# A transformer block with a top-2 mixture of experts: the first sparse expert takes the last chunk's tokens densely, and six dense blocks run inside the block loop

## Chip, cores and metric

One core of one Trainium2 chip. The time is microseconds of device time for one execution of the whole program; lower is better. The kernel before has a median of 142.83 us over 3 runs (141.09 to 143.65).

## What is computed

The input x has 4 sequences of 512 tokens of 128 features (2048 tokens). The first half of the reference normalises x, passes it through a gated two-matrix network whose weights decay from chunk to chunk of 64 tokens, and adds the result to x. The second half is a mixture of experts with 8 experts, two per token and a capacity of 640 slots per expert:

```python
x = x + attn(layernorm(x), w0, w1, w2)       # silu(x@a0) * (x@a2) @ a1, 8 chunks in order, weights scaled by 1 - LR*loss
xf = layernorm(x).reshape(2048, 128)
probs = softmax(xf @ router_w + router_b)
topk_p, topk_i = top_k(probs, 2); topk_p /= topk_p.sum(-1)
# rank of each assignment within its expert; kept while rank < cap = 640
buf[slot] = xf[token]                                        # 8 experts x 640 slots
h  = gelu(einsum('ecd,edf->ecf', buf, w1) + b1)              # D = 128, F = 256
eo = einsum('ecf,efd->ecd', h, w2) + b2
out[token] += eo[slot] * weight
x = x + out
```

## The kernel before, in words

The kernel is written engine by engine: each of the five engines (TensorE "pe", VectorE "dve", ScalarE "act", GpSimd "pool", SyncE "sp") has its own straight program, and the order on each engine is the order in which the program is written. Engines meet only through semaphores. Nothing reorders work; an instruction whose wait is not met holds everything behind it on its engine.

**Stage 1, the chunks.** Eight chunks (NC = 8) of 256 tokens (NM = 2 tiles of 128 rows) pass through the first network. Each chunk's router result is found two chunks later. For each chunk GpSimd scatters the token rows to a table `slots` in memory, four indirect DMAs per chunk (two tiles by two choices), in `spread(c, ...)` at L475. The slot number is computed by `position` on TensorE and `place` on VectorE.

**Stage 2, expert 0 densely.** Expert 0 is not gathered: all tokens go through it, chunk by chunk (`dense_up` L1143, `dense_gelu` L641, `dense_down` L1153, `dense_bias` L883), and `dense_add` (L935) adds the result to the residual `x1_all`, times a gate that is zero for tokens that did not choose expert 0. In TensorE's program this follows the last chunk. VectorE also computes here, once, the overflow flag (L876, L878), the late slots that are used only on overflow (L899 to L913), and `dense_gate` (L918 to L927).

**Stage 3, the block loop.** The other seven experts (SPARSE = 7) have five blocks (NJ = 5) of 128 slots each, 35 blocks. Per block TensorE transposes the rows (`turn_block` L1198), multiplies up (`up_block`, 4 matmuls, L1208) and down (`down_block`, 4 matmuls, L1217); ScalarE does two gelus (L663); VectorE copies the transposed rows (`take_block` L946), adds the bias (L961) and multiplies by the token's weight (L964); GpSimd scatters the result rows to a table `chosen` by one indirect DMA per block (`send`, L539). TensorE transposes two blocks ahead and multiplies up one block ahead. `by_expert` runs experts 0 and 1 and the last written out, and the four between in a hardware loop of two passes. At an expert's first block VectorE also reads the meta data of the new rows (`read_meta` L951 to L955) and, from the third expert on, waits until the scatters of the expert two before have landed (`result_sent`).

SyncE loads the slots of the first sparse expert (L377, L378) after its waits on `dispatched`, which GpSimd signals after its last `spread`, and on all scatters of `spread` having landed (L367). It stores the residual to memory (`store_x1` L386) between the slot loads of experts 2 to 5, and reads it back in another order as `x1_own` (L393).

**Stage 4, the end.** `take_lower` and `take_upper` (L291, L298) read `chosen` back in four pieces each, VectorE adds the lower pieces to `x1_own` (L996) and the upper ones to that (L1001), and four stores write the output.

Of the kernel before, what the change touches and what calls it, by code (L numbers as in the profile page):

```python
# [18 lines left out]
ALU = mybir.AluOpType  # L19
# [8 lines left out]
P = 128  # L28
# [3 lines left out]
TOP = 2  # L32
# [6 lines left out]
def block_kernel(nc, x, w0, w1, w2, router_w, router_b, we1, be1, we2, be2, out):  # L39
# [17 lines left out]
    BEGUN = 2  # L57

# [8 lines left out]
    with ExitStack() as ctx:  # L67
# [22 lines left out]
        base_row = sb("base_row", [1, NM, E], BF16)  # L90
        minus_half = sb("minus_half", [P, NC * NM])
# [68 lines left out]
        dense_w1 = sb("dense_w1", [P, EF])  # L160
        dense_w2 = sb("dense_w2", [P, NEF, P])
# [6 lines left out]
        dense_gate = sb("dense_gate", [P, NC, NM])  # L168
        we1_sb = sb("we1_sb", [P, 2, EF])
# [63 lines left out]
        count_ready, most_ready, overflow_ready = sem("count_ready"), sem("most_ready"), sem("overflow_ready")  # L233
        after_step, after_ready, rank_ready = sem("after_step"), sem("after_ready"), sem("rank_ready")
# [20 lines left out]

        def by_expert(step):

            def run(eng, n):
                step(0, 0, 0)
                step(1, 1, 0)  # L260
                with eng.Fori(0, (n - 3) // 2) as i:
                    step(2 * i + 2, 0, i + 1)
                    step(2 * i + 3, 1, i + 1)
                step(n - 1, 0, n // 2)
            return run


        def first(e):
            return isinstance(e, int) and e == 0

        def last_expert(e):
            return isinstance(e, int) and e == SPARSE - 1

        def pairs_before(e):

            return not (isinstance(e, int) and e < 2)
# [28 lines left out]

        block = ctx.enter_context(nc.Block())
# [3 lines left out]
        def _(sp):  # L310
# [3 lines left out]
            for h in range(2):  # L314
                part = slice(h * CHUNK, (h + 1) * CHUNK)
                sp.dma_start(x_all[part, 0, :, :],
                             x[h::2, 0:CHUNK, :].rearrange("m s d -> s m d")).then_inc(x_first, 16)
# [24 lines left out]
            def load_expert(e, q):  # L342
                sp.dma_start(we1_sb[:, q], we1[bass.ds(e + 1, 1)].rearrange("o d f -> (o d) f")).then_inc(we_loaded[q], 16)
                sp.dma_start(we2_sb[:, q], we2[bass.ds(e + 1, 1)].rearrange("o (f p) d -> p (o f) d", p=P))\
                    .then_inc(we_loaded[q], 16)

            sp.dma_start(dense_w1[:, :], we1[0]).then_inc(dense_w, 16)
            sp.dma_start(dense_w2[:, :, :], we2[0].rearrange("(f p) d -> p f d", p=P)).then_inc(dense_w, 16)
# [17 lines left out]
            for r in range(NR):  # L366
                sp.wait_ge(rows_sent[r], 16 * NM * TOP * (NC // NR))  # L367

            def load_slots(e, q, pairs):
                if pairs_before(e):  # L370
                    sp.wait_ge(xsT_in_psum, NJ * e - NJ)
                    sp.wait_ge(xs_read, 2 * e)
                rows_of = slots[bass.ds((e + 1) * T, CAP), :].rearrange("(p j) r -> p j r", j=NJ)
                begin = 0
                if first(e):
# [3 lines left out]
                if pairs_before(e):  # L379
                    sp.wait_ge(eo_in_psum, NJ * e - NJ)  # L380
                    load_expert(e, q)

            def store_x1(b):
# [4 lines left out]
            for e in range(SPARSE):  # L388
                load_slots(e, e % 2, e // 2)
                if e >= 2 and e - 2 < B:  # L390
                    store_x1(e - 2)
# [3 lines left out]

# [11 lines left out]
        def _(pool):  # L407
# [41 lines left out]
            stepped(pool.tensor_copy(base_row[:, :, :], expert_base[0:1, :, :]))  # L449
            stepped(pool.tensor_tensor(twice_id[:, :], expert_id[:, 0, :], expert_id[:, 0, :], ALU.add))  # L450
# [53 lines left out]
            spread(NC - 1, range(NM * TOP))  # L504
# [4 lines left out]
            with pool.If(flag > 0):  # L509
                for r in range(NR):  # L510
                    pool.wait_ge(rows_sent[r], 16 * NM * TOP * (NC // NR))
# [19 lines left out]
            pool.sem_inc(dispatched, 1)  # L531

            pool.wait_ge(chosen_zero, 16)

            def send(e, q, pairs):
                for j in range(NJ):
                    pool.wait_ge(result_ready, NJ * e + j + 1)
                    settle(pool, "pool")
                    pool.indirect_dma_start(  # L539
                        chosen, bass.IndirectOffsetOnAxis(ap=dst[:, q, j:j + 1], axis=0),  # L540
                        result[:, q, j, :], None, bounds_check=T * TOP - 1, oob_is_err=False)\
                        .then_inc(result_sent[q], 16)

            by_expert(send)(pool, SPARSE)
# [3 lines left out]
        def _(act):  # L548
            act.preload_act_table(ACT.Silu)
# [104 lines left out]
            for c in range(3, NC):  # L654
                dense_gelu(c)

            def experts(e, q, pairs):
                for j in range(NJ):
                    block = slice(j * P, (j + 1) * P)
                    for f in range(NEF):  # L660
# [614 lines left out]
```

## Time and profile before

| | |
|---|---|
| median of 3 runs | 142.83 us (141.09 to 143.65) |
| the profiled execution: its time, and its span from first to last instruction | 141.25 us, 139.6 us |
| TensorE matmul busy | 115.6 us (83%) |
| VectorE busy | 95.7 us (69%) |
| GpSimd busy | 84.1 us (60%) |
| ScalarE busy | 67.7 us (49%) |
| mean granted TensorE clock | 0.945 of full speed |

All times inside the trace are microseconds from the span's start. The 1.65 us between the profiled time and the span lie around the program. The stages lie at about 0 to 61 (chunks), 61 to 79 (dense expert 0), 79 to 126 (block loop) and 126 to 140 (end). A busy share over the whole span says little here, since each stage has another limit.

### The profile page before, as it was taken

The numbers are of one execution on the slowest core, as the hardware profiler recorded it, in microseconds if no ns is written. First come the engines' busy times: TensorE is split into PE (matmuls) and PEld (weight loads), VectorE is DVE, ScalarE is ACT, GpSimd is POOL, SyncE is SP. The second block draws the span as 40 slices with busy tenths as digits, with TensorE's granted clock in tenths as the row PEclk, the third lists the DMA queues.
The fourth block names the chain that finished last, engine by engine and source line by source line (L and its number), as shares of the span: only waits on it lengthen the run. The fifth ranks groups of instructions, "written<-read, shape, count | busy, mean of one in ns | idle before, by whom it ended". The sixth has DMA issues, their size and how long they took to land.

```text
span 139.6 us, 3184 instructions
## 1 busy us (share of the span) xinstructions
PE 115.6 (83%) x876; PEld 101.8 (73%) x878; DVE 95.7 (69%) x433; ACT 67.7 (49%) x199; POOL 84.1 (60%) x119
## 2 busy tenths in 40 slices
PE   6688799999999999999999998999998999380000
PEld 2277789898989989785889787899987999370000
DVE  0479798776868685856589758967777675544361
ACT  3063476958686673858524154464545556130000
POOL 5581745177676777677876007787778777778000
PEclk9999999999999999999999999999999999877555
DMA  1789999963131313033311523668587686138395
GB/s 33 217 217 317 398 242 312 420 247 123 41 116 41 121 39 136 19 136 120 137 61 39 138 79 112 172 167 201 177 193 208 170 222 224 51 79 294 122 313 193
DMA packets 16693, 23.20 MB, mean 166 GB/s; under 512 B 2288, under 2 KB 10250, under 8 KB 16550
## 3 DMA queue, kind: packets, MB, share of 16 engines
q1 hardware_dynamic: 13958, 18.00, 42.2%
q0 software_dynamic: 2144, 3.99, 8.6%
q10 hardware_dynamic: 576, 1.05, 2.2%
q8 instruction: 6, 0.10, 0.3%
q14 instruction: 9, 0.07, 0.2%
HBM read 9.98 MB, written 13.52 MB: 168 GB/s over the span
## 4 chain that ended last, share of the span: by engine, by line
PE 54%; DVE 18%; DMA 9%; issue 7%; POOL 4%; SPq 1%; ACT 1%; POOLq 1%; DVEq 1%
PE outp L1050 9%; PE gu L1208 8%; PE outp L1217 6%; PE gu L1153 5%; PE gu L1143 5%; DMA chosen<-result,dst 5%; DVE biased L961 3%; PE gu L1040 3%; PE gu L1042 3%; PE gu L1041 3%; PE outp L1079 3%; DMA picked<-chosen 3%; DVE xsT L946 2%; DVE prod L790 2%; DMA x_all<-in_L_attn_x_dram 2%
## 5 line engine op out<-in xcount | busy, mean ns | idle before, releaser
L539 POOL DMA_INDIRECT chosen<-result,dst x35 | 34.5, 987 | 18.4 <-issue 14.3
L475 POOL DMA_INDIRECT slots<-rows,slot_i x32 | 31.7, 991 | 12.2 <-issue 9.1
L663 ACT ACTIVATE hidden<-gu,b1T 128x128 f32<-128x128 f32 x70 | 22.2, 365 | 24.7 <-PE gu L1208 24.4
L1208 PE MATMUL gu<-xsT,we_sb 128*128 128x128 f32 x140 | 23.9, 296 | 3.9 <-DVE xsT L946 3.6
L1208 PEld LDWEIGHTS gu<-xsT,we_sb 128*128 128x128 f32 x140 | 19.1, 198 | 7.0 <-DVE xsT L946 6.0
L1217 PE MATMUL outp<-we_sb,hidden 128*128 128x128 f32 x140 | 22.3, 285 | 0.1
L1217 PEld LDWEIGHTS outp<-we_sb,hidden 128*128 128x128 f32 x140 | 19.2, 199 | 0.6 <-ACT hidden L663 0.3
L1040 PE MATMUL gu<-xnT_high,w_high 128*128 128x256 f32 x56 | 17.4, 311 | 0.0
L961 DVE TENSOR_TENSOR biased<-outp,b_sb 128x128 f32<-128x128 f32 x35 | 10.1, 289 | 8.8 <-PE outp L1217 8.0
L1050 PE MATMUL outp<-w_sb,prod 128*128 128x128 f32 x128 | 16.1, 279 | 0.0
L1041 PE MATMUL gu<-xnT_rest,w_high 128*128 128x256 f32 x56 | 15.8, 283 | 0.0
L1042 PE MATMUL gu<-xnT_high,w_rest 128*128 128x256 f32 x56 | 15.8, 281 | 0.0
L1050 PEld LDWEIGHTS outp<-w_sb,prod 128*128 128x128 f32 x128 | 14.9, 192 | 0.0
L567 ACT ACTIVATE gated<-gu,s_cur 128x512 f32<-128x512 f32 x16 | 10.4, 687 | 7.1 <-DVE s_cur L826 5.4
L964 DVE TENSOR_TENSOR result<-biased,wgt 128x128 f32<-128x128 f32 x35 | 10.3, 294 | 1.2
L946 DVE COPY xsT<-turned 128x128 f32<-128x128 f32 x35 | 9.9, 284 | 1.4 <-PE turned L1198 1.0
L790 DVE TENSOR_TENSOR prod<-gated,gu 128x512 f32<-128x512 f32 x16 | 10.8, 681 | 0.0
L1041 PEld LDWEIGHTS gu<-xnT_rest,w_high 128*128 128x128 f32 x56 | 10.7, 192 | 0.0
L1042 PEld LDWEIGHTS gu<-xnT_high,w_rest 128*128 128x128 f32 x56 | 10.7, 191 | 0.0
L1040 PEld LDWEIGHTS gu<-xnT_high,w_high 128*128 128x128 f32 x56 | 10.7, 190 | 0.0
L1198 PE MATMUL turned<-ident,xs 128*128 128x128 f32 x35 | 9.4, 274 | 0.0
L641 ACT ACTIVATE dense_hidden<-gu,b1T 128x256 f32<-128x256 f32 x16 | 6.6, 470 | 5.5 <-PE gu L1143 5.4
(145 smaller groups left out, 208.3 us busy)
## 6 DMA issues: line engine op xcount, KB each, us to landing
slots<-blank SPq DMA_DIRECT2D x1, 2640.0 KB, 9.8
rows_kept<-rows SPq DMA_DIRECT2D x8, 264.0 KB, 2.4
chosen<-zeros SPq DMA_DIRECT2D x1, 2048.0 KB, 11.2
xs<-slots SPq DMA_DIRECT2D x6, 330.0 KB
we_sb<-in_L_ffn_w_dram SPq DMA_DIRECT2D x14, 128.0 KB
picked<-chosen SPq DMA_DIRECT2D x6, 256.0 KB, 3.8
x_rows<-x_all SPq DMA_DIRECT2D x4, 256.0 KB
x_own<-x_rows SPq DMA_DIRECT2D x1, 1024.0 KB, 6.8
```

What stands on the lines that cost most here:

```text
L475: pool.indirect_dma_start(slots, bass.IndirectOffsetOnAxis(ap=slot_i[:, c, n:n + 1], axis=0), rows[:, c % NR, n // TOP, n % TOP, :], None, ...
L539: pool.indirect_dma_start(chosen, bass.IndirectOffsetOnAxis(ap=dst[:, q, j:j + 1], axis=0), result[:, q, j, :], None, bounds_check=T * TOP ...
L663: act.activation(hidden[:, f, block], hid_ps[:, NEF * ((q + j) % 2) + f, 0:P], ACT.Gelu, bias=b1T[:, bass.ds(NEF * (e + 1) + f, 1)]).then_ ...
L790: dve.tensor_tensor(prod[:, 2 * n:2 * n + 2, :], gated[:, 2 * n:2 * n + 2, :], gu[:, 1, 2 * n:2 * n + 2, :], ALU.mult).then_inc(prod_ready, 1)
L946: dve.tensor_copy(xsT[:, j * P:(j + 1) * P], xsT_ps[:, (q + j) % 2, 0:P]).then_inc(xsT_ready, 1)
L961: dve.tensor_tensor(biased[:, j:j + 1, :], eo_ps[:, (q + j) % 2, 0:P].rearrange("p (o d) -> p o d", o=1), b2_sb[:, bass.ds(e + 1, 1)], ALU ...
L1040: pe.matmul(gu[:, a, f, :], w_high[:, a, part], xnT_high[:, c, :], start=True, stop=False)
L1041: pe.matmul(gu[:, a, f, :], w_high[:, a, part], xnT_rest[:, c, :], start=False, stop=False)
L1042: mm = pe.matmul(gu[:, a, f, :], w_rest[:, a, part], xnT_high[:, c, :], start=False, stop=True)
L1050: mm = pe.matmul(out_ps[:, m, :], prod[:, f, m * P:(m + 1) * P], w1_sb[:, f, :], start=(f == 0), stop=(f == NF - 1))
L1208: pe.matmul(hid_ps[:, NEF * ((q + j) % 2) + f, 0:P], we1_sb[:, q, f * P:(f + 1) * P], xsT[:, j * P:(j + 1) * P], start=True, stop=True).th ...
L1217: mm = pe.matmul(eo_ps[:, (q + j) % 2, 0:P], hidden[:, f, j * P:(j + 1) * P], we2_sb[:, q, f, :], start=(f == 0), stop=(f == NEF - 1))
```

## The change

- The list `DENSE` names six dense blocks of 128 tokens: expert 0 on the two tiles of chunks 6 and 7, and the first sparse expert (expert 1 of the reference) on the two tiles of chunk 7. The list `BLOCKS` puts them between the 35 slot blocks, ahead of slot blocks 6, 10, 14, 18, 22 and 26; the loop has 41 entries. The dense stage ahead of the loop keeps chunks 0 to 5 (`PRE` = 6).
- Chunk 7's rows for expert 1 are sent to no slot (`base_last` holds a number out of bounds for it). So SyncE loads expert 1's slots once chunks 0 to 6 are scattered, and GpSimd scatters chunk 7 after it has signalled `dispatched`. Expert 2's slots wait for that scatter.
- On overflow chunk 7's rows are all pushed out of bounds (`push`) and the late path scatters them; the flag is computed ahead of `place(NC - 1)`. Five small operations on VectorE compute `last_gate`, expert 1's gate for chunk 7.
- Expert 0's additions to chunks 0 and 1 stay ahead of the loop, eight others run in blocks 1 to 8 of it, and the six of the dense blocks in their places. All stores of `x1_rows` now follow the last slot load and the last addition (`ADDS` = 18).
- The hardware loops are gone: all experts are written out, with constants in place of register arithmetic.
- The second half of the first load of x is issued by ScalarE instead of SyncE. Expert 1's weights are loaded once more beside expert 0's. GpSimd makes `base_last` with two more steps among its constants.

```diff
+    PRE = NC - 2
+    ADDED_LATER = 2
+    DENSE = [(0, c, m) for c in range(PRE, NC) for m in range(NM)] + [(1, NC - 1, m) for m in range(NM)]
+    BLOCKS, at = [], {}
+    for b in range(SPARSE * NJ):
+        if b >= NJ + 1 and (b - NJ - 1) % 4 == 0 and (b - NJ - 1) // 4 < len(DENSE):
+            BLOCKS.append((None, DENSE[(b - NJ - 1) // 4]))
+        at[b] = len(BLOCKS)
+        BLOCKS.append((b, None))
+    ADDS = NC * NM + NM
...
+            stepped(pool.tensor_copy(base_last[:, :, :], expert_base[0:1, :, :]))
+            stepped(pool.memset(base_last[:, :, 1:2], NOWHERE))
...
             spread(NC - 2, range(NM * TOP))
-            spread(NC - 1, range(NM * TOP))
...
             pool.sem_inc(dispatched, 1)
+            spread(NC - 1, range(NM * TOP))
...
             sp.wait_ge(dispatched, 1)
             for r in range(NR):
-                sp.wait_ge(rows_sent[r], 16 * NM * TOP * (NC // NR))
+                sp.wait_ge(rows_sent[r], 16 * NM * TOP * (NC // NR - (r == NR - 1)))
...
+                if e == 1:
+                    sp.wait_ge(rows_sent[NR - 1], 16 * NM * TOP * (NC // NR))
...
+            for e in range(SPARSE):
+                load_slots(e)
+
+            sp.wait_ge(dense_added, ADDS)
+            for b in range(B):
                 part = slice((b % 2) * CHUNK, (b % 2 + 1) * CHUNK)
-                sp.wait_ge(dense_added, NC * NM)
                 sp.dma_start(token_rows(x1_rows, b), x1_all[part, :, b // 2, :]).then_inc(x1_stored, 16)
...
+            load_first(act, 1)
...
+            def flag_overflow():
+                dve.wait_ge(count_ready, 1)
+                dve.tensor_reduce(most[:, :], count_ps, AX.X, ALU.max).then_inc(most_ready, 1)
+                dve.wait_ge(most_ready, 1)
+                dve.tensor_scalar(push[:, :], most[:, :], CAP + 0.5, NOWHERE, ALU.is_gt, ALU.mult).then_inc(push_ready, 1)
+                dve.tensor_scalar(overflow[:, :], most[:, :], CAP + 0.5, None, ALU.is_gt).then_inc(overflow_ready, 1)
+                dve.tensor_scalar(keep[:, :], most[:, :], CAP + 0.5, None, ALU.is_lt).then_inc(keep_ready, 1)
...
             count_picks(NC - 1)
+            flag_overflow()
             place(NC - 1)
...
+            for c in range(2, PRE):
+                dense_bias(c)
+                if c >= PRE - ADDED_LATER:
+                    for m in range(NM):
+                        dense_add(c - PRE + ADDED_LATER, m)
...
+            for i in range(NB):
+                b, dense = BLOCKS[i]
...
+                finish(i)
+                if b and 0 < b <= NM * (PRE - ADDED_LATER):
+                    dense_add(ADDED_LATER + (b - 1) // NM, (b - 1) % NM)
...
-            for c in range(2, NC):
+            for c in range(2, PRE):
                 dense_down(c)
-                if c + 3 < NC:
+                if c + 3 < PRE:
                     dense_up(c + 3)
...
+            for i in range(NB):
+                if i == 0:
+                    up_block(1)
+                if i + 2 < NB and BLOCKS[i + 2][0] is not None:
+                    turn_block(BLOCKS[i + 2][0])
+                if 0 < i < NB - 1:
+                    up_block(i + 1)
+                down_block(i)
```

## Rows read from the trace of the kernel before

**Rows 1.** Timeline of GpSimd: start us, us, engine line op [idle before <- releaser]

```profile
70.14 0.97 POOL L475 DMA_INDIRECT slots<-rows,slot_i  x1 [0.30 <-issue]
...
75.23 0.98 POOL L475 DMA_INDIRECT slots<-rows,slot_i  x1 [0.30 <-issue]
...
84.10 1.00 POOL L539 DMA_INDIRECT chosen<-result,dst  x1 [7.89 <-issue]
...
90.66 0.97 POOL L539 DMA_INDIRECT chosen<-result,dst  x1 [0.42 <-DVE result L964]
...
127.80 1.31 POOL L539 DMA_INDIRECT chosen<-result,dst  x1 [0.30 <-issue]
```

**Rows 2.** Timeline of SyncE's DMA queue, the first slot load and the residual's return

```profile
77.63 0.33 SPq L377 DMA_DIRECT2D xs<-slots  x1
...
111.99 0.47 SPq L393 DMA_DIRECT2D x_own<-x_rows  x1
```

**Rows 3.** DMA issues: tensors, queue, KB each, median us to landing

```profile
rows_kept<-rows SPq DMA_DIRECT2D x8, 264.0 KB, 2.4
...
x_own<-x_rows SPq DMA_DIRECT2D x1, 1024.0 KB, 6.8
...
xs<-slots SPq DMA_DIRECT2D x1, 132.0 KB, 2.1
```

**Rows 4.** Timeline of TensorE and VectorE in the dense stage, 69 to 81

```profile
69.30 0.15 DVE L876 TENSOR_REDUCE most<-turned 128x1 f32<-128x8 f32 x1
...
71.27 0.29 DVE L899 SCALAR_TENSOR_TENSOR over_l<-outp,nowhere 128x128 f32<-128x128 f32 x1 [0.35 <-PE outp L1183]
...
72.91 1.05 PE L1153 MATMUL gu<-dense_w,dense_hidden 128*128 128x128 f32 x8
...
73.19 0.18 DVE L918 TENSOR_TENSOR either<-pick_all 128x16 f32<-128x16 f32 x1
...
74.02 0.41 DVE L883 TENSOR_TENSOR dense_biased<-gu,b_sb 128x256 f32<-128x256 f32 x1
...
76.42 2.84 PE L1153 MATMUL gu<-dense_w,dense_hidden 128*128 128x128 f32 x24
...
77.51 0.42 DVE L883 TENSOR_TENSOR dense_biased<-gu,b_sb 128x256 f32<-128x256 f32 x1 [0.81 <-PE gu L1153]
...
80.17 0.49 DVE L946 COPY xsT<-turned 128x128 f32<-128x128 f32 x2
```

**Rows 5.** Timeline of VectorE in the block loop: results of blocks 0, 6 and 26

```profile
82.96 0.29 DVE L964 TENSOR_TENSOR result<-biased,wgt 128x128 f32<-128x128 f32 x1
...
90.24 0.29 DVE L964 TENSOR_TENSOR result<-biased,wgt 128x128 f32<-128x128 f32 x1
...
113.56 0.29 DVE L964 TENSOR_TENSOR result<-biased,wgt 128x128 f32<-128x128 f32 x1
```

**Rows 6.** The chain that ended last, inside the block loop: start us, us, what

```profile
97.12 0.45 PE gu L1208 x4
...
98.01 0.11 PE turned L1198
...
99.50 0.40 issue
```

**Rows 7.** TensorE's longest wait in the loop, and a window behind it (PEclk column 1.00 is full)

```profile
120.94 1.22 PE L1208 MATMUL gu<-xsT,we_sb 128*128 128x128 f32 x4 [2.19 <-DVE xsT L946]
...
121.00:121.50 0.50, 0.50 (x2) 0.50 (x3) 0.47 (x3) 0.00 (x0) 0.20 (x2) 0.50 0.00 0
```

**Rows 8.** Timeline of VectorE at the end: lower pieces, first upper piece

```profile
127.58 2.75 DVE L996 TENSOR_TENSOR based_on<-picked,x_own 128x512 f32<-128x512 f32 x4 [1.80 <-DMA picked<-chosen]
...
133.13 0.69 DVE L1001 TENSOR_TENSOR final<-based_on,picked 128x512 f32<-128x512 f32 x1 [2.81 <-DMA picked<-chosen]
```

**Rows 9.** The chain that ended last, at the start

```profile
0.90 0.75 SPq L316
...
8.31 0.20 POOL base_row L449
```

More of the change, by code:

```diff
@@ L168, in block_kernel @@
         dense_gate = sb("dense_gate", [P, NC, NM])
+        last_either = sb("last_either", [P, NM])
+        last_differ = sb("last_differ", [P, NM])
+        last_tilted = sb("last_tilted", [P, NM])
+        last_ungated = sb("last_ungated", [P, NM])
+        last_gate = sb("last_gate", [P, NM])
+        push = sb("push", [P, 1])
+        keep = sb("keep", [P, 1])
+        slot_f = sb("slot_f", [P, NM * TOP])
         we1_sb = sb("we1_sb", [P, 2, EF])
@@ L312, in token_rows @@
                 return t[b].rearrange("(c s) d -> s c d", s=CHUNK)
[L314 to L317, printed above, removed]
+            load_first(sp, 0)
             sp.dma_start(w0_sb[:, :], w0).then_inc(w_up, 16)
@@ L988, in _, with finish @@
-            dve.wait_ge(xs_begun, 16)
-            for j in range(BEGUN):
-                take_block(0, 0, j)
-            by_expert(expert)(dve, SPARSE)
+            def finish(i):
+                b, dense = BLOCKS[i]
+                k = dense[0] if dense else b // NJ + 1
+                dve.wait_ge(eo_in_psum, i + 1)
+                dve.tensor_tensor(biased[:, i % NJ, :], eo_ps[:, i % 2, 0:P], b2_sb[:, k, :], ALU.add).then_inc(biased_ready, 1)
+                dve.wait_ge(biased_ready, i + 1)
+                if dense:
+                    gate = dense_gate[:, dense[1], dense[2]:dense[2] + 1] if k == 0 else last_gate[:, dense[2]:dense[2] + 1]
+                    if k == 1:
+                        dve.wait_ge(dense_added, ADDS - NM)
+                    gated_add(dense[1], dense[2], biased[:, i % NJ, :], gate)
+                    return
+                e, j = divmod(b, NJ)
+                dve.tensor_tensor(result[:, e % 2, j, :], biased[:, i % NJ, :], wgt[:, e % 2, j:j + 1].to_broadcast([P, P]),
+                                  ALU.mult).then_inc(result_ready, 1)
@@ L1211, in down_block @@
-            def down_block(e, q, j):
-                pe.wait_ge(hid_ready, NEF * (NJ * e + j) + NEF)
-                if not (first(e) and j < 2):
-                    pe.wait_ge(biased_ready, NJ * e + j - 1)
+                if b == BEGUN:
+                    pe.wait_ge(xs_loaded[0], 16)
+                if e > 0 and j == 0:
+                    pe.wait_ge(xs_loaded[e % 2], 16 * (e // 2) + 16)
+                if b >= 2:
+                    pe.wait_ge(xsT_ready, b - 1)
+                pe.transpose(xsT_ps[:, b % 2, 0:P], xs[:, e % 2, j, 0:P], ident[:, :]).then_inc(xsT_in_psum, 1)
@@ L1218, in down_block @@
                                    start=(f == 0), stop=(f == NEF - 1))
                 mm.then_inc(eo_in_psum, 1)
-            def expert(e, q, pairs):
-                def ahead(step, j, by):
-                    if j + by < NJ:
-                        step(e, q, pairs, j + by)
-                    elif not last_expert(e):
-                        step(e + 1, 1 - q, pairs + q, j + by - NJ)
-                for j in range(NJ):
-                    if first(e) and j == 0:
-                        ahead(up_block, j, 1)
-                        ahead(turn_block, j, 2)
-                    else:
-                        ahead(turn_block, j, 2)
-                        ahead(up_block, j, 1)
-                    down_block(e, q, j)
```

245 lines of the change are left out of this document (121 added, 124 removed).

## The prediction

> **What bounds the kernel now.** I read the timeline of GpSimd first, because the busy shares hide it: GpSimd is busy 60% of the span, but its two runs of indirect DMAs are dense. The scatters of the dispatch end with the one at 75.23; then GpSimd is idle for 7.89 us; then 35 scatters of results run from 84.10 to 127.80 [rows 1]. (127.80 - 84.10) / 34 = 1.285 us each, and one takes 0.97 us and the next follows 0.30 us later even when nothing is waited for. So in the block loop GpSimd is the bound almost from end to end, and the loop's end is its first scatter plus 34 x 1.285 = 43.7 us. The reader is to see that TensorE, busy nearly all the time there, has room: at the last expert VectorE and behind it TensorE wait 2.19 us for scatters to land [rows 7].
>
> Then I read what stands in the 7.89 us. SyncE's first slot load is at 77.63, 2.40 us after the last dispatch scatter (its landing), and the rows are there 2.1 us later [rows 2, 3], at 79.7. But at that time TensorE is still at the dense downs of chunks 5 to 7 (76.42 for 2.84 us), and VectorE, at its dense adds, comes to the first copy of the block loop only at 80.17 [rows 4]. So the slots were late by almost nothing: two causes end within half a microsecond of each other. Taking away the one alone gives nothing; the change takes away some of both.
>
> **The change, part by part.**
>
> *Slots earlier.* The last scatter of chunk 6 is at 70.14 [rows 1]; plus 2.40 and 2.1 the first slots are there at 74.7 instead of 79.7. Nobody can use them then (below), so this has 3 us and more of cover. Chunk 7's four scatters (5.1 us) run in the time in which GpSimd idled, to about 77 or 78, also if reading the flag and the branch cost it 1 us first. Expert 2's slots then land near 82 and are needed after block 3, past 85. Cost zero.
>
> *The dense stage.* TensorE loses two ups and two downs here. Its new limit is VectorE: down(4) waits for bias(2), which stood at 74.02, hidden behind ups that are gone. VectorE's chain in front of bias(2) grows. The flag goes ahead of place(7), with three operations more (push, keep, and the split reduce of `place`), spaced at 0.1 to 0.2 us as the one at 69.30 is long; part of it fills a wait for TensorE, so I take 0.33 of 0.5. The five operations of `last_gate` are the like of the five from 73.19 to 74.02: 0.8 us [rows 4]. Bias(2) then starts at 74.02 + 0.33 + 0.8 = 75.15, and down(4) at 75.15 + 0.41 + 0.07 = 75.63. A bias follows the start of its down by 1.09 us (76.42 to 77.51), so bias(4) is at 76.72. From 77.51 to 80.17 three chunks of bias and two adds take 0.89 us each; two of them end at 78.5. The first copy of the loop moves from 80.17 to 78.5: 1.7 us earlier, of the 5 us by which the slots come earlier.
>
> *The loop.* With the same start-up, block 0's result moves from 82.96 to 81.26 [rows 5]. If GpSimd stayed the bound it would end 1.7 us earlier at least (up to 2.4, since its first scatter came 1.14 us after the first result, against 0.42 later in the loop). But TensorE gets six blocks more. One slot block is 0.45 up (at 97.12), 0.44 down (from there to 98.01) and 0.11 transpose, 1.0 us, with no gap in it [rows 6]. A dense block has no transpose: 0.9 at least; up to 1.18 if it costs what an average block of the loop costs, (113.56 - 82.96) / 26. I take 0.93, the steady row being nearest: 6 x 0.93 = 5.6 us. Four dense adds more than before stand in the loop (0.24 us each, 0.89 less a bias of 0.42, halved); VectorE has three operations of 0.29 us [rows 5] in 1.0 us, so most hides: 0.2 us, bounds 0 and 1.0. The six dense blocks' own adds stand where a weight multiply stands in a slot block: nothing. Writing out the loops takes away gaps like the 0.40 us at 99.50, where VectorE comes to a new pass [rows 6]; three such boundaries lie ahead of block 26: -0.8, bounds -1.2 and, since written-out code could stop for its own fetching as that gap might be too, +0.5.
>
> Result 26, the first after the last dense block, was at 113.56 and comes at 113.56 - 1.7 + 5.6 + 0.2 - 0.8 = 116.9. Its scatter starts 0.42 us later (90.24 to 90.66 [rows 1, 5]), and the last one 8 x 1.285 = 10.3 us after that, since behind the last dense block GpSimd is again the slower: 127.6, against 127.80. GpSimd's own chain would end at 125.4 to 126.1, so it has waited some 2 us in between for results. That is where the gain goes: five blocks of TensorE (4 x 1.0 + 0.93 and a boundary's share, some 0.3, so 5.2) for four scatters (5.14), at six places, while the head start of 1.7 us is spent in a loop that was near balance already. Sum of the loop: -0.2 us (-2.4 at GpSimd's own bound; +1.5 with 1.18 for a dense block).
>
> *Waits that are new or moved.* The wait for scatters at the last expert (2.19 us) goes: result 30 now comes after these have landed. It cost nothing before, as GpSimd was behind anyway. Dense blocks of expert 1 wait for all earlier adds on the same engine: these are done in order, nothing.
>
> *The end.* The residual's way back was finished long ago (issued at 111.99 [rows 2], 6.8 us [rows 3], so 118.8) when VectorE began with the lower pieces at 127.58 [rows 8]. Now its four stores wait for the last dense addition, at about 116. Four issues of 0.5 to 0.7 [rows 2, 9] and a landing of 2.4 (a store of like size [rows 3]) give 121, x1_own is there at 121.3 + 6.8 = 128.1, or later, as the lower pieces are read at the same time. The lower adds need 2.75 us and the first upper one came at 133.13 [rows 8], so up to 130.3 this is hidden. SyncE's lower pieces stand behind its wait for the stores, but they need scatter 29, at 127.6 - 5 x 1.285 = 121, landed. The last scatters now share the DMA engines with one megabyte more: I take +0.3, bounds 0 and 1.5.
>
> *The start.* The second load of x is issued beside the first instead of behind it: one issue, 0.75 us [rows 9], less on the path to the first normalisation. But the path goes on through GpSimd's constants, which get two steps of 0.20 us and their waits [rows 9], some 0.5 us. Sum -0.1, bounds -0.7 and +0.5. The two weight loads more on SyncE's queue stand ahead of nothing due before 25 us.
>
> The Trainium skill weighs in here ("DMA: Bandwidth & Descriptors", section "Issuing engines are not separate DMA queues"): issuing from several engines at once saves only the sequencer's time, and all transfers share 16 engines. By that rule the gain at the start ends at the one issue, and it speaks against hoping for more; the row allows the same 0.75 us at most.
>
> *Sum.* -0.1 - 0.2 + 0.3 = 0.0 us. Against the profiled execution: span 139.6, time 141.2. The median of the runs is 1.6 us above that one's time, so I give 142.7 for the median, a shade under the 142.83 of before, since more of my bounds lie below than above in the loop.
>
> **The rivals.**
>
> 1. *GpSimd stays the bound.* The dense blocks vanish in TensorE's slack, VectorE catches up at the boundaries, and the loop ends by GpSimd's chain: -1.7 to -2.4 us, with the start 140.4. For it: the 2.19 us of waiting shows that TensorE had slack. Against it: that slack plus the head start is about 4 us, and six blocks are 5.6.
>
> 2. *The new gap in front of down(4) costs TensorE its clock* (the slower side). Between down(3), which ends near 73.9, and 75.6 TensorE now waits 1.7 us for VectorE. In the trace a wait of 2.19 us left the granted clock at 0.50, and four matmuls then took 1.22 us [rows 7]. 1.7 is less, but not by much. If the clock falls, downs 4 and 5 run at half speed: three downs take 2.84 us [rows 4], so two more times 0.9 are +1.8 us. TensorE now being the bound, nearly all of it reaches the end: 144.5. It decides from the point at which the clock falls before 75.6; at the end of the loop the same half clock cost nothing before.
>
> The Trainium skill says of this ("TensorE: Matmul & The Clock Gate", section "Part 1: The HAM clock gate") that the throttled state is the default and that activity releases it. By that rule any emptying of TensorE's program is a danger, and 144.5 would be the time; the row of the loop shows that it happens in this kernel.
>
> 3. *The residual comes back too late.* Stores wait until all dense additions are done. If they land slowly (twice the 2.4 us) and x1_own shares its way with the lower pieces (10 us instead of 6.8), it is there at 133, the first lower adds end 0.7 us later and the rest at 135.8, where the upper ones were to begin at 133.1 and follow the pieces, so the output is about 1.5 us late: 144.3.
>
> 4. *The change doesn't do what it says:* the block loop starts as late as before because VectorE's chain, not the slots, held it, and longer. Then the start gain of 1.7 is 0 to 0.7 and the sum is +1.0 to +1.7: 144.
>
> **How the numbers follow.** Forecast (balance, 141.5 to 143.7) 0.50; rival 1 0.20; rival 2 0.12; rival 3 0.08; rival 4 0.10. The likeliest gives 142.7. The range takes in rival 1 with its bound and the rivals of the slow side: 140.3 to 144.9. About 2% is what a measurement of this kernel tells from no change (before spans 1.8% in three runs): 139.97 and 145.69. Beyond the lower one lies only rival 1 with every bound in its favour, or luck of the runs: 0.13. Beyond the upper one two slow rivals must come together, or one with the loop's upper bound: 0.14. Within: 0.73.
>
> **What would show each step.** The first slot load near 72.6; the first copy of the loop near 78.5; a wait of TensorE of about 1.7 us ahead of down(4), with the granted clock there full; the first scatter near 82; scatters with waits for results in the middle of the loop and back to back in the last nine; the last one near 127.6 and no wait on `result_sent`; x1_own landed before 130.3. I am wrong if the scatters stay back to back throughout (rival 1), if a window behind 75 shows half clock (rival 2), if the lower adds wait for x1_own (rival 3), or if the first copy is at 79.5 or later (rival 4). Most open is the price of a dense block inside the loop.

## The result and the profile after

The changed kernel takes 144.89 us (median of 4 runs, 144.72 to 145.22) against 142.15 us for the kernel before (4 runs, 141.09 to 143.65): ratio 1.0221, 95% interval 1.0136 to 1.0306. The ratio leaves out the run of 143.65 us, which fell in a slower state of the chip, and so is larger than the ratio of the two medians. The changed kernel is slower, by 2.2% as best estimate; whether by less or more than 2% these runs don't settle. I had forecast no change, 142.7 us in 140.3 to 144.9. The time lies just inside the upper end of that range, but the kernel did change, and the forecast of no change failed. The profiled execution took 145.22 us with a span of 143.6; that of before 141.25 and 139.6. So 4.0 us of span are to be found.

The end of the chain first: start us, us, what, in the changed kernel.

```profile
128.60 5.54 DMA chosen<-result,dst
134.14 0.02 issue
134.16 0.32 SPq L298
...
135.75 3.98 DMA picked<-chosen
139.73 0.02 issue
139.75 0.69 DVE final L1038
```

The last scatter of results starts at 128.60, where it started at 127.80 [rows 1]: +0.8 us. From there to the first upper piece being asked for it takes 5.56 us. In the kernel before:

```profile
127.80 2.54 DMA chosen<-result,dst
130.36 0.32 SPq L298
```

That is 2.56 us, so +3.0. From there to the end it is 143.6 - 134.16 = 9.4 against 139.6 - 130.36 = 9.2: +0.2. The three make the 4.0 us. Three quarters of the loss lie in one wait: for a scatter of 64 KB to land, that is, until its semaphore tells that all its bytes are in memory.

What else is under way then is seen in SyncE's queue:

```profile
72.67 0.33 SPq L383 DMA_DIRECT2D xs<-slots  x1
...
116.42 3.04 SPq L395 DMA_DIRECT2D x_rows<-x_all  x4
124.36 0.33 SPq L397 DMA_DIRECT2D x_own<-x_rows  x1
125.02 0.80 SPq L291 DMA_DIRECT2D picked<-chosen  x2
134.16 2.01 SPq L298 DMA_DIRECT2D picked<-chosen  x4
```

The slots are loaded at 72.67, 5 us sooner, as the change means to. But the residual's stores are issued from 116.42, land 4.7 us each in the median, and the megabyte of x1_own is asked for at 124.36, just ahead of the lower pieces and 4.2 us ahead of the last scatter. Before, it was asked for at 111.99 [rows 2]. The windows show what that does to the 16 DMA engines; the last two columns are their busy share and GB/s. Before:

```profile
118.00:124.00 6.00, 3.81 (x21) 3.57 (x21) 2.64 (x11) 1.73 (x6) 4.48 (x6) 0.73 0.14 43
124.00:130.00 6.00, 1.13 (x8) 0.87 (x7) 3.43 (x8) 0.36 (x1) 4.20 (x4) 0.78 0.75 222
130.00:134.00 4.00, 0.00 (x0) 0.00 (x0) 1.02 (x2) 0.00 (x0) 0.00 (x0) 0.50 0.61 184
```

After:

```profile
118.00:124.00 6.00, 6.00 (x52) 5.74 (x51) 4.75 (x20) 3.62 (x12) 4.49 (x5) 1.00 0.89 209
124.00:130.00 6.00, 0.86 (x6) 0.52 (x4) 1.17 (x4) 0.14 (x1) 4.36 (x5) 0.72 0.81 236
130.00:134.00 4.00, 0.00 (x0) 0.00 (x0) 1.66 (x3) 0.00 (x0) 0.00 (x0) 0.50 0.73 251
```

A lull of six microseconds with 14% use has become one with 89%, and in the ten behind it the engines are busy for 81% and 73% instead of 75% and 61%.

What lands just ahead of the last scatter is seen at the four lower pieces (256 KB each, two asked for by SyncE and two by ScalarE). First before, then after: when ScalarE's two were asked for, and the time to landing of all four.

```profile
L291 ACTq DMA_DIRECT2D picked<-chosen x2: 350/403/456, 124.1 to 124.5; - x2
...
DMA to landing us min/median/max: 3.8/4.5/5.1
```

```profile
L291 ACTq DMA_DIRECT2D picked<-chosen x2: 367/411/455, 125.0 to 125.4; - x2
...
DMA to landing us min/median/max: 6.5/7.5/8.4
```

The last lower piece landed at 124.5 + 5.1 = 129.6 before and at 125.4 + 8.4 = 133.8 after; the last scatter was in 0.7 us later before (130.3) and 0.3 us later after (134.1). x1_own itself had landed at 129.2. So two megabytes, x1_own and the lower pieces behind it, were asked for ahead of the last scatter instead of one, and the scatter comes in right behind the last of them. All traces of this case show the same: the last scatter lands 0.2 to 0.7 us behind the last lower piece.

The dense stage, against [rows 4]: VectorE and TensorE.

```profile
75.19 0.74 DVE L898 TENSOR_TENSOR dense_biased<-gu,b_sb 128x256 f32<-128x256 f32 x2
...
75.75 2.02 PE L1191 MATMUL gu<-dense_w,dense_hidden 128*128 128x128 f32 x16 [1.49 <-DVE dense_biased L898]
76.92 0.42 DVE L898 TENSOR_TENSOR dense_biased<-gu,b_sb 128x256 f32<-128x256 f32 x1 [0.98 <-PE gu L1191]
...
78.68 0.48 DVE L979 COPY xsT<-turned 128x128 f32<-128x128 f32 x2
```

Bias(2) is at 75.19 (forecast 75.15), TensorE waits 1.49 us ahead of down(4), the first copy is at 78.68 (forecast 78.5). The granted clock stays full through that wait (the third column from the right):

```profile
74.00:76.00 2.00, 0.51 (x5) 0.35 (x4) 1.76 (x10) 0.25 (x1) 1.62 (x2) 1.00 0.71 214
```

The block loop, against [rows 1] and [rows 5]: results of blocks 0 and 26, and GpSimd's scatters where it waited, and the last.

```profile
81.36 0.29 DVE L1005 TENSOR_TENSOR result<-biased,wgt 128x128 f32<-128x128 f32 x1
```

```profile
117.22 0.29 DVE L1005 TENSOR_TENSOR result<-biased,wgt 128x128 f32<-128x128 f32 x1
```

```profile
82.49 1.01 POOL L543 DMA_INDIRECT chosen<-result,dst  x1 [6.17 <-DVE result L1005]
...
91.32 1.08 POOL L543 DMA_INDIRECT chosen<-result,dst  x1 [1.36 <-DVE result L1005]
...
97.30 0.97 POOL L543 DMA_INDIRECT chosen<-result,dst  x1 [1.02 <-DVE result L1005]
...
118.29 1.07 POOL L543 DMA_INDIRECT chosen<-result,dst  x1 [0.59 <-issue]
...
128.60 0.97 POOL L543 DMA_INDIRECT chosen<-result,dst  x1 [0.30 <-issue]
```

The scatters, back to back before, now stop ahead of the blocks behind a dense one (6, 10 and 26 are shown). The last eight follow back to back. The wait of 2.19 us at the last expert [rows 7] is gone, and gained nothing.

At the start, the changed kernel's TensorE begins chunk 2's transposes at 18.69 against 18.60 before: the earlier load and GpSimd's two steps cancel (experiment 7, with the two steps moved, begins them at 18.24).

### The profile page after: what moved, and what is told of

It reads as the page before. It is cut to its first block, busy times and chain, and to the rows that moved or that the text cites. A ratio compares the mean times of both kernels' runs of the same rounds, so it can differ in the third digit from the quotient of the medians.

```text
span 143.6 us, 2994 instructions
## 1 busy us (share of the span) xinstructions
PE 116.6 (81%) x901; PEld 102.9 (72%) x901; DVE 98.1 (68%) x447; ACT 69.4 (48%) x207; POOL 84.3 (59%) x121
## 4 chain that ended last, share of the span: by engine, by line
PE 56%; DVE 17%; DMA 9%; POOL 5%; issue 5%; ACT 3%; POOLq 1%; SPq 1%; DVEq 0%
PE gu L1256 13%; PE outp L1267 11%; PE outp L1087 9%; DMA chosen<-result,dst 4%; DMA picked<-chosen 3%; ACT gated L570 3%; PE gu L1181 3%; PE gu L1077 2%; PE gu L1078 2%; PE gu L1079 2%; PE gu L1191 2%; PE turned L1239 2%; DMA x_all<-in_L_attn_x_dram 2%; PE outp L1116 2%; DVE prod L810 2%
## 5 line engine op out<-in xcount | busy, mean ns | idle before, releaser
L666 ACT ACTIVATE hidden<-gu,b1T 128x128 f32<-128x128 f32 x82 | 25.6, 364 | 24.3 <-PE gu L1256 24.3
L1256 PE MATMUL gu<-xsT,we_sb 128*128 128x128 f32 x140 | 23.2, 290 | 2.0 <-DVE xsT L979 1.9
L1256 PEld LDWEIGHTS gu<-xsT,we_sb 128*128 128x128 f32 x140 | 18.2, 190 | 4.9 <-DVE xsT L979 2.6
L1267 PE MATMUL outp<-we_sb,hidden 128*128 128x128 f32 x140 | 21.6, 276 | 0.0
L1267 PEld LDWEIGHTS outp<-we_sb,hidden 128*128 128x128 f32 x140 | 18.4, 192 | 0.4 <-ACT hidden L666 0.4
L996 DVE TENSOR_TENSOR biased<-outp,b_sb 128x128 f32<-128x128 f32 x41 | 11.9, 291 | 8.1 <-PE outp L1267 7.3
L427 POOL TENSOR_TENSOR rstd<-var,minus_half 128x4 f32<-128x4 f32 (+2 forms) x4 | 4.1, 1024 | 7.3 <-DVE var L693 7.3
```

The costliest lines, as they stand in the source:

```text
L666: act.activation(hidden[:, f, i % NJ * P:(i % NJ + 1) * P], hid_ps[:, NEF * (i % 2) + f, 0:P], ACT.Gelu, bias=b1T[:, NEF * k + f:NEF * k + ...
L1256: pe.matmul(hid_ps[:, NEF * (i % 2) + f, 0:P], w[:, f * P:(f + 1) * P], tokens, start=True, stop=True).then_inc(hid_in_psum, 1)
L1267: mm = pe.matmul(eo_ps[:, i % 2, 0:P], hidden[:, f, i % NJ * P:(i % NJ + 1) * P], w[:, f, :], start=(f == 0), stop=(f == NEF - 1))
```

## The experiments

Each kernel was timed on the same chip as the kernel before, and its ratio goes by that. From one measurement to the next the median of before lay between 141.6 and 142.2 us, so kernels of different experiments are best compared by their ratios. The edits are shown shortened.

**1. Without the residual's way through memory.**

```diff
-            sp.wait_ge(dense_added, ADDS)
-            for b in range(B): ... sp.dma_start(token_rows(x1_rows, b), x1_all[...])
-            sp.wait_ge(x1_stored, 16 * B)
-            sp.dma_start(x1_own, x1_rows ...)
+            sp.dma_start(x1_own, x ...)        # early, behind the zeros of chosen
```

> The changed kernel without the residual's way through memory: the four stores of x1_rows are left out and x1_own is filled early from the input x, so the output lacks the first network and expert 0. Theory A (the late return of the residual crowds the last scatters of results off the DMA engines): the last scatter lands in 2.5 to 3 us instead of 5.54, the upper pieces are asked for at about 131.3 instead of 134.16, and the time falls by 2.5 to 3.5 us, to about 142. Rival B (the last scatter lands late because the lower pieces themselves are read closer to it, at 125.0 instead of 123.7): landing stays above 4.5 us, the time falls by less than 1 us. The last scatter's start stays at 128.6 by both.

Measured: 142.23 us (10 runs), ratio 1.0014 (0.9972 to 1.0055). The last scatter starts at the same time and the upper pieces are asked for 2.19 us later:

```profile
128.63 0.97 POOL L538 DMA_INDIRECT chosen<-result,dst  x1 [0.30 <-issue]
```

```profile
130.82 1.74 SPq L298 DMA_DIRECT2D picked<-chosen  x4
```

The last scatter lands in its old time, and nearly the whole 2.2% is the residual's late return. Rival B is not excluded by this run alone, as the lower pieces, too, are asked for sooner (124.51, 4.1 us ahead of the last scatter as before, against 3.6 us in the changed kernel); experiment 2 excludes it.

**2. Late stores only.**

```diff
             (stores as in the changed kernel)
-            sp.dma_start(x1_own, x1_rows ...)   # late
+            sp.dma_start(x1_own, x ...)         # early
```

> The changed kernel with its late stores of x1_rows kept, but x1_own filled early from the input x (the output lacks the first network and expert 0). If the read of x1_own (1 MB from 124.4) is what crowds the last scatter: as without the return at all, about 142. If the stores (116.4 to 124.3) are: as the changed kernel, 144.9. Theory A expects the first, within 0.5 us.

Measured: 142.28 us (10 runs), ratio 1.0002 (0.9965 to 1.0040). The upper pieces are asked for at 131.30, 2.66 us behind the last scatter's start (128.64). The lower pieces are asked for at 124.87, 3.8 us ahead of the last scatter and so hardly sooner than in the changed kernel (3.6), and yet it lands in 2.66 us and not in 5.54: rival B falls. So the read of x1_own is what costs; the stores, in the same place, cost next to nothing by themselves. They only set when the read can begin.

**3. The kernel before with a late return, and nothing else of the change.**

```diff
             for e in range(SPARSE):
                 load_slots(e, e % 2, e // 2)
-                if e >= 2 and e - 2 < B:
-                    store_x1(e - 2)
+            sp.wait_ge(eo_in_psum, NJ * (SPARSE - 1))
+            for b in range(B):
+                store_x1(b)
             sp.wait_ge(x1_stored, 16 * B)
```

> The kernel before with only this part of the change: its four stores and the read of x1_own are issued after the last expert's loads, once block 29 is multiplied down (near 116.9), so that the read starts near 124 as in the changed kernel. Theory A: the last scatter, still at 127.8, lands in 5 to 6 us instead of 2.54 and the time grows by 2.5 to 3.5 us. Rival B: below 1 us.

Measured: 144.79 us (4 runs), ratio 1.0163 (1.0083 to 1.0244). The chain of this kernel:

```profile
127.97 5.97 DMA chosen<-result,dst
133.95 0.02 issue
133.97 0.32 SPq L298
```

The last scatter starts 0.17 us later than before [rows 1] and takes 5.97 us to land. This part alone turns the kernel before into one as slow as the changed one: 3.4 us from one wait, 3.6 us of span.

**4. The return split by age of the chunks.** Chunks 0 to 5 are stored and read back during experts 4 to 7, chunks 6 and 7 after the last dense addition, each read in four DMAs, one for each sequence.

```diff
+                if e in (3, 4): ... return_store(b, 0, PRE, x1_stored)      # two b each
+                if e in (5, 6): ... return_load(b, 0, PRE)                  # 24 partitions each
+            sp.wait_ge(dense_added, ADDS)
+            for b in range(B): return_store(b, PRE, NC, x1_stored_late)
+            sp.wait_ge(x1_stored_late, 16 * B)
+            for b in range(B): return_load(b, PRE, NC)                      # 8 partitions each
```

> The changed kernel with the residual's return split: chunks 0 to 5 are stored and read back from the load of expert 4's slots on, chunks 6 and 7 after the last dense addition. Theory A: only a quarter of the bytes is left at the end, so the last scatter lands in 2.5 to 3.5 us and the time falls by 2 to 3 us against the changed kernel, to 142 to 143. Rival B: less than 1 us. Eight more issues on SyncE could delay expert slots or weights: then TensorE would wait on them, which I expect below 0.3 us.

Measured: 144.57 us (4 runs), ratio 1.0166 (1.0075 to 1.0258). Missed: a quarter of the bytes, and hardly any gain. The late reads were issued from 121.16, yet the lower pieces, which wait for scatter 29, could be asked for only at 127.27, though that scatter had started at 121.98:

```profile
121.16 1.29 SPq L395 DMA_DIRECT2D x_own<-x_rows  x4
127.27 0.82 SPq L291 DMA_DIRECT2D picked<-chosen  x2
```

The engines were not full then: from 122 to 126 they are 60% busy and move 110 GB/s. The reads fill only 8 partitions with 8 KB each, and the trace shows what this does: their 32 packets of 8 KB are under way from 122.05 to 125.41, never more than 8 at a time, though there are 16 engines. A scatter tells its landing by 16 updates of its semaphore. Eight of scatter 29's came at 124.13 to 124.19, 2.2 us after its start, and the last eight only at 127.07 to 127.21, just behind the last of the four reads (127.03). The trace doesn't name the engine of an update, but this is what it looks like when half of the engines do their part of the scatter in the usual time and the other half have the reads to carry first. The bytes queued are not the measure by themselves.

The last scatter (128.36) was late here as well, 5.03 us, though the reads were over: the lower pieces, asked for 3.6 us later than in the kernel before and only 1.1 us ahead of it, landed up to 133.2.

**5. The changed kernel without return and without dense blocks.**

```diff
-    DENSE = [(0, c, m) for c in range(PRE, NC) for m in range(NM)] + [(1, NC - 1, m) for m in range(NM)]
+    DENSE = []                                   # on the kernel of experiment 1
```

> The changed kernel without the residual's way through memory and without the six dense blocks (left out: those, the first network and part of expert 0 in the output). It shows what the dense blocks cost the scatters. If they are paid in full by GpSimd's waits (my loop theory), the scatters run back to back from about 82.5 and the last one starts at 82.5 + 43.7 = 126.2 instead of 128.6, and the time is 2.4 us below the kernel without the return, about 139.8. Rival: the dense blocks were hidden and other things cost the waits; then the last scatter stays past 128.

Measured: 139.86 us (2 runs), ratio 0.9873 (0.9841 to 0.9906), 2.4 us below experiment 1; by the ratios, which take out the difference between the two measurements, 1.4% or 2.0 us.

```profile
82.75 1.01 POOL L538 DMA_INDIRECT chosen<-result,dst  x1 [6.16 <-DVE result L1000]
...
126.58 0.97 POOL L538 DMA_INDIRECT chosen<-result,dst  x1 [0.30 <-issue]
```

126.58 - 82.75 = 43.8 us for 34 scatters, 1.289 each: GpSimd's own pace again. So the dense blocks cost 2.0 us at the last scatter (128.63 to 126.58), by making GpSimd wait. Counted from the first scatter to the last, which leaves out that this execution began its loop 0.2 us later, it is 2.3 us.

**6. Stores split, read in one piece.**

```diff
+                if e >= 3: ... return_store(e - 3, 0, PRE)
+            sp.wait_ge(dense_added, ADDS)
+            for b in range(B): return_store(b, PRE, NC)
             sp.wait_ge(x1_stored, 16 * 2 * B)
             sp.dma_start(x1_own[:, :, :], x1_rows ...)
```

> The changed kernel with chunks 0 to 5 of the residual stored between the loads of experts 4 to 7, chunks 6 and 7 (256 KB) after the last dense addition, and x1_own read back in one piece behind them, as in the changed kernel. The read should be issued near 121 instead of 124.4. Theory A (what counts is how many bytes are queued ahead of the last scatters): the last scatter lands in 3 to 4.5 us instead of 5.54 and the time falls by 1 to 2 us, to 143 to 144. If instead the earlier kernel with the split return failed because of the scatters of expert 6 landing late (its lower pieces were asked for only at 127.3), this one should ask for them at 125.5 or earlier.

Measured: 143.29 us (4 runs), ratio 1.0118 (1.0092 to 1.0144). x1_own is asked for at 120.22, the last scatter (128.40) lands by 131.94: 3.5 us. The lower pieces are asked for at 125.85, a little later than expected: now the read lies on scatter 29's landing. The last scatter is no longer behind the read: x1_own landed at 125.1, 3.3 us before it started, but the lower pieces were asked for 2.6 us ahead of it instead of the 4.1 us of the kernel before, and it is these, landing up to 131.4, that it came in behind. Half of the loss is back.

**7. The front.** VectorE does bias(2) and bias(3) as soon as they are possible, GpSimd makes `base_last` later.

```diff
+            dense_bias(2)                        # ahead of the reduce of the late slots
             dve.wait_ge(late_step, 5)
...
+            dense_bias(3)                        # ahead of last_either
-            for c in range(2, PRE):
+            for c in range(4, PRE):
...
             rstd2_of(0)
+            (the two base_last steps, moved here from the constants)
```

> The changed kernel with VectorE's bias(2) and bias(3) pulled ahead of the rest of the late slots and of the gates, so that down(4) needn't wait 1.5 us for them, and with GpSimd's two steps for base_last moved behind the first normalisations. If VectorE's chain is what held the block loop's start, as I predicted: the first copy of the loop moves from 78.7 to about 77.3, the last scatter from 128.6 to about 127.4, and the time falls by 1 to 1.4 us to 143.6. If the loop's own pace sets the end (it was near balance), less than 0.5 us. The last scatter's landing stays at 5 to 6 us.

Measured: 143.85 us (4 runs), ratio 1.0170 (1.0126 to 1.0213). Downs 3 to 5 now run in one piece, and the first copy is at 76.96:

```profile
72.76 3.00 PE L1193 MATMUL gu<-dense_w,dense_hidden 128*128 128x128 f32 x24
```

```profile
80.77 1.01 POOL L543 DMA_INDIRECT chosen<-result,dst  x1 [4.91 <-DVE result L1007]
...
126.97 0.97 POOL L543 DMA_INDIRECT chosen<-result,dst  x1 [0.30 <-issue]
```

The first copy comes 1.7 us sooner and so does the last scatter, 1.6 us: what is gained at the front arrives at the end. The scatter still needs 5.25 us to land (132.22). Of the 1.7 us, some 0.4 us are there before VectorE's new order has done anything, as the transposes of chunk 2 begin at 18.24 instead of 18.69: the five kernels with GpSimd's two steps moved begin them at 18.24 to 18.57, the six that have the steps among the constants at 18.46 to 18.97. The rest, 1.3 us, is VectorE's. So VectorE's chain held the start of the loop, not the slots. Of the span 1.9 us are gone, of the medians 1.0; by the ratios it is 0.5%, with intervals that overlap, so what it's worth in time is less sure than what the traces show.

**8. All of it, dense blocks four slot blocks earlier.**

```diff
-        if b >= NJ + 1 and (b - NJ - 1) % 4 == 0 ...
+        if b >= 2 and (b - 2) % 4 == 0 ...       # with the edits of 6 and 7
```

> Both of these together, with the six dense blocks four blocks earlier in the loop (ahead of slot blocks 2, 6, 10, 14, 18, 22), so that the last dense addition comes near 111 and the residual's return is over before the lower pieces are read. Theory A: x1_own is read by 122, the last scatter lands in about 2.6 us; the last scatter starts at about 128 (1.3 earlier by the front, 0.7 later by the earlier blocks). Time about 141.2, 1% below the kernel before. If GpSimd's chain suffers more from the early dense blocks than I count, 142 to 143.

Measured: 142.66 us (10 runs), ratio 1.0078 (1.0039 to 1.0118). Last scatter at 127.38, x1_own asked for at 119.23 and landed at 124.1, the lower pieces asked for at 124.98, 2.4 us ahead of the last scatter, which lands in 3.9 us. The stores stood behind SyncE's wait for the last expert's weights, though the additions were done.

**9. The late stores ahead of the last expert's loads.**

```diff
+                if e == 5:
+                    sp.wait_ge(dense_added, ADDS)
+                    for b in range(B): return_store(b, PRE, NC)
```

> The kernel with both repairs and the earlier dense blocks, in which SyncE now stores chunks 6 and 7 ahead of the last expert's loads instead of behind them, and chunks 0 to 5 by two after experts 4 and 5. In the one without this the last dense addition was done some 3 us before the stores began (113.6), and x1_own was read from 119.2 on, into the landing of expert 6's last scatter (start 121.0, lower pieces asked for at 125.0). Theory A: the read starts at 116 to 117 and is over by 121.5; scatter 29 and the last one land in 2.5 to 3 us, the lower pieces are asked for at about 123.7 and the time falls by 1 to 1.5 us, to 141.2 to 141.6, no slower than the kernel before. If late landing has another cause, the time stays at 142.7.

Measured: 141.97 us (12 runs), ratio 1.0005 (0.9970 to 1.0040). x1_own asked for at 116.92, the last scatter (127.87) landed in 2.71 us. But TensorE waited 1.4 us for the last expert's slots, now behind the stores, which moved the last scatter by 0.5 us.

**10 and 11. Slots, then stores, then weights; and the dense blocks ahead of 4, 8, ... 24.**

```diff
                 sp.dma_start(xs[:, q, begin:NJ], ...)
+                if e == SPARSE - 1:
+                    sp.wait_ge(dense_added, ADDS)
+                    for b in range(B): return_store(b, PRE, NC)
...
-        if b >= 2 and (b - 2) % 4 == 0 ...
+        if b >= 4 and (b - 4) % 4 == 0 ...       # in 11 only
```

> The last kernel with the last expert's slots loaded ahead of the four late stores again, its weights behind them: the stores had held the slots back, and TensorE waited 1.4 us for them. Expected: that wait gone, the last scatter from 127.9 to 127.4, x1_own read from about 116.5, landing of the last scatter 2.5 to 3 us, time 0.4 us lower, 141.5: no different from the kernel before. More than 1 us lower would say that the pace of the loop matters less than I count.

> The same with the dense blocks two slot blocks later (ahead of 4, 8, 12, 16, 20, 24). By the pace of the loop a dense block costs GpSimd less the later it comes (1.285 us per scatter against 1.0 to 1.1 per slot block): last scatter 0.2 to 0.3 us earlier, near 127.1. By the return it costs: the read of x1_own starts 2 us later, near 118.5, and ends near 123.5, into the landing of scatter 29 (120.7). If the two cancel, the time is that of the other within 0.3 us; if the return is what counts, it is 0.5 to 1 us slower.

Measured: 141.14 us (12 runs), ratio 0.9947 (0.9917 to 0.9976), and 140.83 us (12 runs), ratio 0.9939 (0.9906 to 0.9972). The chain of the second:

```profile
126.93 3.20 DMA chosen<-result,dst
130.14 0.02 issue
130.15 0.32 SPq L298
```

Both beat the kernel before by half a per cent and the changed kernel by more than 2%. In the first TensorE now waited 0.6 us for the weights (in the second 1.5), but the scatters lost nothing by it: from the first to the last they take 46.55 us (81.16 to 127.71), as in experiment 8 (80.83 to 127.38) and 0.45 us less than in experiment 9. The last one came at 127.71 and not at 127.4 only because the first one came 0.3 us later too. The second's dense blocks cost less pace (80.80 to 126.93, 46.13 us) and its read was asked for at 117.07, hardly later than the first's 116.95, so I had counted the price of the return too high. Their intervals overlap: which of the two is better is not settled.

## Why the prediction was wrong

**The step that failed is "The end".** I had seen that the stores now wait for the last dense addition and that x1_own shares the DMA engines with the last scatters, and took +0.3 us, bounds 0 and 1.5. It measured +3.0 us. I had looked only at when x1_own itself is due (130.3), and followed the consumer of that transfer. By that sign nothing was wrong: the stores landed at 124.3 and not at 121, but x1_own was there at 129.2, where I had 128.1. The price is paid by another transfer, the small one on which everything at the end waits: the last scatter lands in 5.54 us instead of 2.54. Experiments 1, 2 and 3 show it from three sides. Between the two stand the lower pieces, behind which the last scatter lands in every trace. Whether holding these back until it has landed would help as much is not tested. My rival 3 had the right place and the wrong mechanism: it let the lower adds be late (they were, to 134.2 and beyond) and priced that at 1.5 us, but the upper pieces were asked for only at 134.16, so the lower adds weren't what the end waited for.

The Trainium skill states the rule that I had cited at the start of the kernel and not applied at its end ("DMA: Bandwidth & Descriptors", section "Issuing engines are not separate DMA queues"): transfers of all issuing engines run on the same 16 engines and interleave. This case's trace agrees, with 2.54 us for GpSimd's scatter and 5.54 with one megabyte more of SyncE's in front of it. The same page of the Trainium skill ("Anatomy of one DMA — SWDGE (gpsimd) path") gives some 2.0 us as the fixed cost of a DMA that GpSimd issues, with its bytes on top; the 2.19 us of experiment 1 agrees with that.

**A second term was mis-sized: the scatter behind its result.** I took 0.42 us, from the rows at 90.24 and 90.66. These do not belong together: 90.24 is the seventh result. The scatter at 90.66 is the sixth, and its result is the sixth too, one row earlier in the kernel before:

```profile
89.52 0.29 DVE L964 TENSOR_TENSOR result<-biased,wgt 128x128 f32<-128x128 f32 x1
```

From the start of the result to the start of a scatter that waited for it there are 90.66 - 89.52 = 1.14 us, and in the changed kernel 82.49 - 81.36 = 1.13, 91.32 - 90.25 = 1.07 and 118.29 - 117.22 = 1.07. That makes 0.65 us more on the last scatter: with it, 116.9 + 1.07 + 10.3 = 128.3 against 128.60 measured. The busy engine hid it, since back to back the same latency is covered; each time GpSimd runs dry, it costs 0.8 us from the result's end.

**What held.** The front: 78.68 for 78.5, and experiment 7 shows that VectorE's chain was its cause. The loop: result 26 came 35.9 us after result 0, where I had 35.6 (5.6 for six dense blocks, 0.2 for adds, -0.8 for the written-out loops, on 30.6); the parts are not measured one by one. GpSimd turned from the bound into one that waits, 2.0 us at the last scatter (experiment 5), so rival 1 fell. Rival 2 fell too: TensorE waited 1.49 us and kept 1.00 of its clock. Rival 4 fell, the copy having come 1.5 us earlier. The start came out at +0.09 us for -0.1, but its two parts were some 0.4 us each and cancelled (experiment 7, as far as traces that differ by 0.3 us there can tell), so the near hit is partly luck.

So the gain of the change was real at each place that it names (slots 5 us sooner, loop 1.5 us sooner), was more than used up by the dense blocks in the loop (the last scatter 0.8 us later), and the loss came from an ordering in SyncE's queue that I had costed at a tenth of its price. With that ordering repaired, the front shortened and the dense blocks earlier, the same idea is worth 0.6% (0.3 to 0.9%; experiment 11).

What stays open: what holding back the lower pieces would be worth; what writing out the loops is worth by itself; and whether a better spacing of the dense blocks exists than every four.

## What to carry to other kernels

When a step is moved later, ask not only who needs its data but which small transfer on the critical path will be under way beside it, and price that transfer's landing with all the bytes that are asked for ahead of it, the moved ones and those that stood there already. A bulk transfer that is harmless in the middle of this kernel costs 3 us when it stands ahead of the last reads and the last 64 KB. And pair a consumer with its producer by number, not by the nearest row: a latency read between mismatched rows looks far too short.

## What the runs showed of the hardware

- A scatter of 128 rows of 512 bytes landed 2.2 to 2.7 us after its start where the one megabyte of the lower pieces had been asked for 3.7 to 4.1 us ahead of it (before; experiments 1, 2, 5, 9, 10), 3.2 to 3.9 us after it where that lead was 2.4 to 3.3 us (11, 6, 8), 5.0 us where it was 1.1 us (4), and 5.2 to 6.0 us where a second megabyte had been asked for just ahead of the lower pieces (7, the changed kernel, 3). In each of the 13 traces it landed 0.2 to 0.7 us behind the last of these reads. (The leads are counted from SyncE's first lower piece.)
- Four reads that fill 8 partitions each had never more than 8 packets under way at a time, and held back 8 of the 16 updates of a scatter's semaphore by 3 us, while the other 8 came in the usual 2.2 us (experiment 4).
- An indirect DMA on GpSimd that waited for a result starts 0.8 us after that result's end, while one that follows another starts 0.30 us after that one's end.
- TensorE kept the full clock through a wait of 1.49 us, where one of 2.19 us had ended at half [rows 7].
- With the four stores of the residual (1 MB) under way, the engines were busy for 89% of 118 to 124 at 209 GB/s, and yet the stores cost next to nothing (experiment 2: 142.28 us with them, 142.23 without); the one landing in that time that SyncE waited for, scatter 29's, let it ask for the lower pieces 0.4 us later (124.87 instead of 124.51).
